# Even chunks of a mixture of experts made by VectorE from PSUM, odd ones with one GpSimd product; an output projection taken one tile later

**Profiler page.** One profiled execution on the slowest core, in us unless ns is written; L12 is line 12 of the kernel. 1 busy time (PEld: TensorE's weight loads), 2 busy tenths in 40 slices (PEclk: granted clock), 3 DMA queues, 4 the chain that ended last, 5 costly groups with the idle time before them and its releaser, 6 DMA issues. The chain is left out here.

```text
span 3029.0 us, 44581 instructions
## 1 busy us (share of the span) xinstructions
PE 2480.0 (82%) x13859; PEld 1594.6 (53%) x13859; DVE 1667.1 (55%) x4392; ACT 1050.4 (35%) x2062; POOL 1337.6 (44%) x1662
## 2 busy tenths in 40 slices
PE   0799699999999778867979959887878878748865
PEld 0477466666666445554447746554545445427333
DVE  2676433333333467764366754676667667741655
ACT  0455222222222155532235525544445444310211
POOL 0233388850000155642423326886778777710231
PEclk9899699999999879987989969998989998755775
DMA  7000000000000030001200000000000000022000
GB/s 175 1 1 1 1 1 1 0 2 0 0 0 0 0 90 2 2 1 51 62 1 1 1 1 1 1 1 1 1 0 1 1 1 1 1 56 56 0 0 28
DMA packets 48881, 41.11 MB, mean 14 GB/s; under 512 B 11681, under 2 KB 38059, under 8 KB 48715
## 3 DMA queue, kind: packets, MB, share of 16 engines
q1 hardware_dynamic: 45555, 32.69, 4.2%
q10 hardware_dynamic: 3120, 6.29, 0.6%
q0 software_dynamic: 48, 0.13, 0.0%
HBM read 36.74 MB, written 2.36 MB: 13 GB/s over the span
## 5 line engine op out<-in xcount | busy, mean ns | idle before, releaser
L1235 DVE TENSOR_TENSOR big_b<-big_b,psum 128x512 f32<-128x512 f32 x256 | 176.0, 688 | 428.8 <-PE psum L1190 373.0
L1179 PEld LDWEIGHTS psum<-big_a,big_b 128*128 128x128 f32 x2048 | 268.6, 192 | 121.5 <-issue 121.5
L1210 ACT ACTIVATE big_b<-psum 128x512 f32<-128x512 f32 x256 | 153.0, 598 | 514.4 <-PE psum L1188 514.4
L470 POOL TENSOR_TENSOR all_rstd<-all_spread,minus_half 128x4 f32 x56 | 56.4, 1041 | 554.1 <-DVE all_spread L434 554.0
L1188 PE MATMUL psum<-xnT,big_a 128*128 (+1 forms) x512 | 264.0, 597 | 9.0 <-PEq L1041 9.0
L1179 PE MATMUL psum<-big_a,big_b 128*128 128x128 f32 x2048 | 269.6, 275 | 0.0
L1190 PE MATMUL psum<-xnT,big_a 128*128 (+1 forms) x512 | 262.7, 595 | 0.0
L1888 POOL TENSOR_TENSOR big_a<-big_a 128x512 f32<-128x512 f32 x133 | 174.4, 1311 | 192.0 <-DVE big_a L1862 191.8
L738 POOL TENSOR_TENSOR big_b<-big_b 128x960 f32<-128x960 f32 x64 | 114.6, 1791 | 308.0 <-DVE big_b L712 308.0
L1637 PEld LDWEIGHTS psum<-big_b,big_a 128*128 128x128 f32 x1600 | 218.7, 206 | 48.5 <-issue 47.2
L1637 PE MATMUL psum<-big_b,big_a 128*128 128x128 f32 x1600 | 231.8, 292 | 0.0
(11 more groups left out here) (355 smaller groups left out, 5044.7 us busy)
## 6 DMA issues: line engine op xcount, KB each, us to landing
big_b<-expert_weights SPq DMA_DIRECT2D x64, 128.0 KB, 3.1
big_a<-kernel_pad SPq DMA_DIRECT2D x8, 1024.0 KB, 9.7
big_a<-in_L_ffn_w_gate_dram ACTq DMA_DIRECT2D x1, 2048.0 KB, 11.8
big_a<-in_L_ffn_w_up_dram ACTq DMA_DIRECT2D x1, 2048.0 KB, 17.2
out_dram<-x SPq DMA_DIRECT2D x8, 256.0 KB, 2.3
big_a<-in_L_ffn_down_w_dram SPq DMA_DIRECT2D x1, 1536.0 KB, 8.2
big_b<-in_ctx_dram SPq DMA_DIRECT2D x1, 1440.0 KB
wq<-in_L_xattn_Wq_dram SPq DMA_DIRECT2D x2, 256.0 KB, 4.1
```

The source lines that it names most:

```text
L1179: ins = pe.matmul(sum_bank[order.index(e) % SUMS][:, j * P:(j + 1) * P], hidden[c % HIDDEN][r, j * P:(j + 1) * P], parts[c][2][r, :], star ...
L1210: act.activation(acted[c % 2], gate_bank[c % 2][:, :], ACT.Silu).then_inc(silu_ok.sem, 1)
L1235: dve.tensor_tensor(hidden[c % HIDDEN], acted[c % 2], up_bank[c % 2][:, :], ALU.mult).then_inc(h_ok.sem, 1)
```

**Old kernel.**

| | us |
|---|---|
| median of 3 runs (lowest, highest) | 3025.91 (3025.69, 3036.37) |
| the profiled execution's own time | 3030.69 |
| its span | 3029.0 |
| PE busy (82% of the span) | 2480.0 |
| DVE busy (55%) | 1667.1 |
| POOL busy (44%) | 1337.6 |
| ACT busy (35%) | 1050.4 |

**Reference program.**

```python
# layer 1, attention of 16 heads of 8 ("attention16")
attn = softmax(clip(einsum('bhqd,bhkd->bhqk', q, k) * scale, -10000, 10000))
x = x + gate * (einsum('bhqk,bhkd->bqhd', attn, v) @ Wo + bo)
...
# layer 2, feed-forward: 8 experts (hidden 384) and a shared one (hidden 128) on normed tokens
g, u = split(normed @ gate_up_w[e].T)
y_e = (silu(g) * u) @ down_w[e].T
out = sum_e comb[:, e] * y_e + shared(normed)
...
# layer 3, attention of 4 heads of 32: of 120 scores the 32 largest stay
scores = where(vision_mask, Q @ K.T / sqrt(32), -inf)
topv, topi = top_k(scores, 32);  probs = softmax(topv)     # put back at topi, zero elsewhere
attn_mean = mean over heads;  c_t = (attn_mean @ V) * text_mask
x = layernorm(x_text) * (1 + mod_gate * scale_in) + mod_gate * shift_in   # scale, shift from c_t
```

**Change tried.** In the joined stage even chunks are made by VectorE alone: (tanh + 1) * gate straight from PSUM, then times up. For odd chunks ScalarE adds the one to tanh, and one GpSimd product is left of two. The key masks move from GpSimd to ScalarE, which now scales the keys out of PSUM; so do the negation of the maxima and the token mask of the shares, and the factor 1/4 of the mean goes into the values. The tokens are turned in another bank, and the offsets of the attention's steps are spread further. In `attention16` the output projection and its addition to `x` come one tile later, with two buffers for the mixed heads.

```diff
 # attention16
-            oT, inverse, bv_wide = cut(P), cut(P), cut(P)
+            oT, inverse, bv_wide = [cut(P) for _ in range(2)], cut(P), cut(P)
...
 # TensorE; behind = m - 1, last = m - 2, older = m - 3
-                        if 0 <= behind:
-                            project(behind)
+                        if 0 <= last:
+                            project(last)
...
 # VectorE
                         if ahead < B:
                             clip(ahead, 0)
+                        if 0 <= older:
+                            residual(older)
+                        if ahead < B:
                             clip(ahead, 1)
-                        if 0 <= behind:
+                        if 0 <= behind < B:
                             outputs(behind)
-                            residual(behind)
...
 # feed_forward2_attention3
             def on_vector(k):
-                return k % 3 == 0
+                return k % 2 == 0
...
             def tiles_at(k, o):
-                return [G * a + j for j in range(G) for a in [(k - o - 9 - 6 * j) // C - 1]
-                        if (k - o - 9 - 6 * j) % C == 0 and 0 <= a < NG]
+                return [G * a + j for j in range(G) for a in [(k - o - 12 - 6 * j) // C - 1]
+                        if (k - o - 12 - 6 * j) % C == 0 and 0 <= a < NG]
...
 # TensorE, chunk k
                             after(pe, tanh_ok, k - 1)
-                            after(pe, prod_ok, k - 1)
+                            if on_vector(k):
+                                after(pe, prod_ok, k - 1)
                             pe.matmul(gate_bank[k % 2][:, :], parts(c)[0], tokens, ...)
+                            if on_vector(k):
+                                hidden_done(pe, k - 2)
+                            else:
+                                after(pe, prod_ok, k - 1)
                             pe.matmul(up_bank[k % 2][:, :], parts(c)[1], tokens, ...)
-                        for a in groups_at(k, 3):
-                            keys(a)
+                        for a in groups_at(k, 7):
+                            turn_tokens(a)
                         for n in tiles_at(k, 3):
                             values(n)
-                        for a in groups_at(k, 6):
-                            turn_tokens(a)
-                        for a in groups_at(k, 7):
+                        for a in groups_at(k, 9):
+                            keys(a)
+                        for a in groups_at(k, 10):
                             queries(a)
                         for n in tiles_at(k, -1):
                             scores(n)
-                        for n in tiles_at(k, 6):
+                        for n in tiles_at(k, 7):
                             turn_probs(n)
-                        for n in tiles_at(k, 7):
+                        for n in tiles_at(k, 8):
                             mix(n)
-                        for n in tiles_at(k, 8):
+                        for n in tiles_at(k, 9):
                             film_products(n)
...
 # ScalarE
                     def keys(a):
                         act.wait_ge(*k_made(a + 1))
-                        after(act, k_ok, 4 * a)
-                        act.copy(k_plain, a_bank[:, 0:GK]).then_inc(plain_ok.sem, 1)
+                        after(act, s_made, 4 * a)
+                        for h in range(HEADS3):
+                            ins = act.activation(kT[:, h, :], a_bank[:, 0:GK], ACT.Copy, scale=head_masks[:, h:h + 1])
+                        ins.then_inc(k_ok.sem, 1)
...
                     def exponentials(n):
...
+                        act.mul(minus_max, best[:, 0, :, 0], -1.0).then_inc(negated_ok.sem, 1)
+                        act.wait_ge(*negated_ok(n + 1))
...
+                    def shares(n):
+                        act.wait_ge(*inverse_ok(n + 1))
+                        after(act, mean_steps, 2 * n - 1)
+                        act.activation(share, total, ACT.Copy, scale=tokmask[:, n:n + 1]).then_inc(share_ok.sem, 1)
...
-                            act.copy(product[k % 3], gate_bank[k % 2][:, :]).then_inc(gate_ok.sem, 1)
+                            if not on_vector(k):
+                                act.copy(product[k % 3], gate_bank[k % 2][:, :]).then_inc(gate_ok.sem, 1)
                             act.activation(acted[k % 3], gate_bank[k % 2][:, :], ACT.Tanh, scale=0.5).then_inc(tanh_ok.sem, 1)
+                            if not on_vector(k):
+                                act.wait_ge(*tanh_ok(k + 1))
+                                act.activation(acted[k % 3], acted[k % 3], ACT.Copy, bias=1.0).then_inc(plus_ok.sem, 1)
...
 # VectorE
-                        then(dve.reciprocal(total, total))
-                        then(dve.tensor_scalar(total, total, 1.0 / HEADS3, None, ALU.mult))
-                        dve.tensor_scalar(share, total, tokmask[:, n:n + 1], None, ALU.mult).then_inc(share_ok.sem, 1)
+                        dve.reciprocal(total, total).then_inc(inverse_ok.sem, 1)
...
                             if on_vector(k):
                                 dve.wait_ge(*tanh_ok(k + 1))
+                                dve.scalar_tensor_tensor(out=product[k % 3], in0=acted[k % 3], scalar=1.0, in1=gate_bank[k % 2][:, :], op0=ALU.add,
+                                                         op1=ALU.mult).then_inc(prod_ok.sem, 1)
                                 dve.wait_ge(*prod_ok(k + 1))
+                                dve.wait_ge(*u_made(k + 1))
                                 after(dve, d_made, k - HIDDEN + 1)
-                                dve.scalar_tensor_tensor(out=hidden[k % HIDDEN], in0=acted[k % 3], scalar=1.0, in1=product[k % 3], op0=ALU.add,
-                                                         op1=ALU.mult).then_inc(hd_ok.sem, 1)
+                                dve.tensor_tensor(hidden[k % HIDDEN], product[k % 3], up_bank[k % 2][:, :], ALU.mult).then_inc(hd_ok.sem, 1)
...
 # GpSimd
-                        pool.tensor_tensor(acted[k % 3], acted[k % 3], product[k % 3], ALU.mult).then_inc(pool_steps.sem, 1)
-                        pool.wait_ge(*pool_steps(k + 1 - vector_count(k + 1)))
-                        pool.tensor_tensor(hidden[k % HIDDEN], acted[k % 3], product[k % 3], ALU.add).then_inc(hp_ok.sem, 1)
+                        pool.tensor_tensor(hidden[k % HIDDEN], acted[k % 3], product[k % 3], ALU.mult).then_inc(hp_ok.sem, 1)
```

More of the change, by code:

```diff
@@ L783, in attention16 @@
             units = [("k", 0), ("q", 0)]
-            for m in range(-1, B + 1):
-                ahead, behind = m + 1, m - 1
+            for m in range(-1, B + 2):
+                ahead, last = m + 1, m - 2
                 if ahead < B:
@@ L789, in attention16 @@
                         units.append(("kq"[ahead % G], ahead // G + 1))
-                if 0 <= behind:
-                    units.append(("o", behind))
+                if 0 <= last:
+                    units.append(("o", last))
             copied = {"q": q_ok, "k": plain_ok, "v": v_ok, "o": x_ok}
@@ L865, in _ @@
                     queries(0)
-                    for m in range(-1, B + 1):
-                        ahead, behind = m + 1, m - 1
+                    for m in range(-1, B + 2):
+                        ahead, behind, last = m + 1, m - 1, m - 2
                         if ahead < B:
                             scores(ahead)
-                        if 0 <= behind:
+                        if 0 <= behind < B:
                             if behind == 0:
@@ L955, in outputs @@
                         dve.wait_ge(*pv_made(m + 1))
-                        after(dve, wo_made, m)
+                        after(dve, wo_made, m - 1)
                         chain.then(dve.reciprocal(inverse, oz_bank[:, P:2 * P]))
-                        dve.tensor_tensor(oT, oz_bank[:, 0:P], inverse, ALU.mult).then_inc(oT_ok.sem, 1)
+                        dve.tensor_tensor(oT[m % 2], oz_bank[:, 0:P], inverse, ALU.mult).then_inc(oT_ok.sem, 1)
                     def residual(m):
@@ L970, in _ @@
                     dve.tensor_tensor(w["bo"][:], w["bo"][:], oz_bank[:, 0:P], ALU.add).then_inc(bias_ok.sem, 1)
-                    for m in range(-1, B + 1):
-                        ahead, behind = m + 1, m - 1
+                    for m in range(-1, B + 2):
+                        ahead, behind, older = m + 1, m - 1, m - 3
                         if ahead < B:
                             clip(ahead, 0)
+                        if 0 <= older:
+                            residual(older)
+                        if ahead < B:
                             clip(ahead, 1)
-                        if 0 <= behind:
+                        if 0 <= behind < B:
                             outputs(behind)
-                            residual(behind)
+                    residual(B - 1)
                     chain_s.close(chain.n)
@@ L1547, in feed_forward2_attention3 @@
             C, S, LAG, HIDDEN = 25, E + 1, 3, 5
```

(72 more changed lines are left out.)

26 lines of the change are left out of this document (12 added, 14 removed).

**Outcome.** Run time went down by 4.5%.

The changed kernel takes 2893.45 us (median; 2890.24 to 2899.08) against 3026.78 us in runs on the same chip: a ratio of 0.9552, 95% interval 0.9533 to 0.9571. The profiled span falls from 3029.0 to 2891.6 us.

| stretch | before, us | after, us | difference |
|---|---|---|---|
| start to the first gate product of the joined stage | 1828.1 | 1816.2 | -11.9 |
| first to last gate product (200 chunks) | 784.4 | 656.2 | -128.2 |
| last gate product to the first product of the convolution | 111.7 | 112.9 | +1.2 |
| from there to the end | 304.8 | 306.3 | +1.5 |

What follows compares the result with a forecast made beforehand. The prediction took PE to pace the joined stage, though not as its only limit, with waits on a loaded GpSimd. From 3026 us it took 95 there and 25 in attention16, giving 2906 us, between 2850 and 2972.

Steps and rivals of the forecast that it cites:

- I take 95 us: Joined stage: most of PE's 127 us of waits for GpSimd's mean and the normalised tokens should go, perhaps 95 us.
- 3.4 to 3.5 us a chunk: Joined stage: expected pace after the change, against 3.93 us before, saving 85 to 105 us.
- the even chunks' gate bank: Joined stage: VectorE now holds this bank, a new limit expected to take part of the gain.
- VectorE's busy time, forecast as unchanged: Joined stage: 33 more two-operation products of 0.87 us, three tiny operations per tile fewer, no change in sum.
- ScalarE's 30 us: Joined stage: ScalarE trades a gate copy for a plus-one and takes the masks, some 30 us more on 364.64.
- GpSimd's 215 us: Joined stage: one GpSimd product on 100 chunks instead of two on 133 removes some 215 us, and the key masks too.
- the tokens' wait, 38 us: Joined stage: 38.2 us of PE's idle time go to the normalised tokens, which wait on GpSimd's powers.
- GpSimd is late because it is loaded: Joined stage: GpSimd's load of 597.40 us makes it late, and the change cuts that load.
- The second chunk of distance: Joined stage: the turned probabilities get two chunks after the mean instead of one, counted as help without its own size.
- I take 25 us: Attention16: VectorE no longer waits 22.7 us for the output projection and PE begins the next scores earlier, 25 us saved.

**Why the prediction was right, and where its terms were off.**

**The main cause.** TensorE paces the joined stage, and it stood idle 128 of 785 us, nearly all of it once per tile for the mean that GpSimd makes of the kept probabilities (90 us) and once per group for the normalised tokens (38 us). After the change it is idle 36 of 657 us, and its products run at a granted clock of 0.97 instead of 0.92, which takes 35 us off the same work. Most of that comes from the new way of making chunks: put alone into the kernel before, it took the stage from 784.4 to 679.1 us, 105 of the 128 us. Within it, VectorE's product from PSUM, kept to every third chunk, gave 17 us; moving chunks off GpSimd and leaving it one operation on the rest gave the other 88. These prices hold in this order: taken out of the changed kernel, where other changes shorten the same waits, the relief of GpSimd's chunk work is worth 29 us (656.2 to 685.5).

How GpSimd's queue held the tile up is seen in the program and in the trace. GpSimd's mean of a tile stands at offset 5 and its fence of the next tile's scores (the mask that it adds to them) at offset -1, six chunks later: the same step, in which it may also have a chunk and the addition of an expert's sum. GpSimd's timeline (start us, length, line) around such a step, and at its end the turn of the probabilities on TensorE that needs the mean, first of a kernel whose joined stage is as before (attention16 alone changed), then of the changed kernel:

```profile
2187.22 1.27 POOL L1891 TENSOR_TENSOR big_a<-big_a 128x512 f32<-128x512 f32 x1 [0.70 <-DVE big_a L1865]
2188.56 1.62 POOL L1893 TENSOR_TENSOR big_a<-big_a 128x512 f32<-128x512 f32 x1
2190.14 0.98 POOL L1937 TENSOR_TENSOR wq<-wq,big_a 128x480 f32<-128x480 f32 x1
2191.20 0.69 POOL L1939 TENSOR_TENSOR wq<-wq 128x240 f32<-128x240 f32 x1
2191.97 0.44 POOL L1942 TENSOR_TENSOR wq<-wq 128x120 f32<-128x120 f32 x1
2192.36 1.21 POOL L1933 TENSOR_TENSOR big_a<-big_a 128x480 f32<-128x480 f32 x1
2193.53 1.27 POOL L1900 TENSOR_TENSOR x<-x,big_a 128x512 f32<-128x512 f32 x1
...
2192.46 0.47 PE L1684 MATMUL psum<-ident,wq 128*120 128x128 f32 x1 [4.91 <-POOL wq L1942]
```

```profile
2140.29 1.27 POOL L1910 TENSOR_TENSOR big_a<-big_a 128x512 f32<-128x512 f32 x1 [3.83 <-DVE big_a L1890]
2141.51 1.69 POOL L1917 TENSOR_TENSOR x<-x,big_a 128x512 f32<-128x512 f32 x1
2143.38 0.99 POOL L1948 TENSOR_TENSOR wq<-wq,big_a 128x480 f32<-128x480 f32 x1 [0.18 <-ACT big_a L1773]
2144.45 0.69 POOL L1950 TENSOR_TENSOR wq<-wq 128x240 f32<-128x240 f32 x1
2145.22 0.49 POOL L1953 TENSOR_TENSOR wq<-wq 128x120 f32<-128x120 f32 x1
2145.67 1.20 POOL L1944 TENSOR_TENSOR big_a<-big_a 128x480 f32<-128x480 f32 x1
...
2146.50 0.27 PE L1680 MATMUL psum<-ident,wq 128*120 128x128 f32 x1
```

In the old form a chunk's 2.9 us stand ahead of the mean's 2.3 us and the fence's 1.2 us, with no gap, and TensorE stands idle for 4.91 us until the mean is there. The maxima on VectorE wait for the fence, and the next products for VectorE. In the changed form one product of 1.3 us is left of the chunk. In this step the 1.7 us addition of an expert's sum stands ahead of the mean as well, but the engine had been idle for 3.83 us before, and TensorE, which turns the probabilities two chunks after the mean and not one, doesn't wait. Over all tiles whose mean falls in the stage, GpSimd worked on average 5.0 us without a gap (of 0.15 us or more) just ahead of a mean in the kernel before, 1.0 us with the new chunks alone and 0.6 us in the changed kernel; the mean began 2.4, 1.1 and 0.7 us after the shares (the inverse sums by which it weighs the heads) were ready.

**The joined stage, "I take 95 us".** The mechanism held and the size was too small: 128 us. The prediction set the stage at 3.4 to 3.5 us a chunk; it came to 3.28 (656.2/200). The idle time fell by 93 us, about the 95 of 127 that were taken. What the sum left out is the clock: with less idle time it rose from 0.92 to 0.97, and the same products took 35 us less. VectorE was expected to take part of the gain through the even chunks' gate bank; that wait is 2.1 us. VectorE's busy time, forecast as unchanged, fell by 24 us: the three tiny operations that left it had taken 43 us (10.2 + 6.5 + 26.4), more than its added products cost (206 us of chunk products against 195), and its new product took 684 ns where 866 were assumed. ScalarE's 30 us (27 measured) and GpSimd's 215 us and the masks (253 together) were right.

The prediction also laid all of the tokens' wait, 38 us, to GpSimd's powers, which VectorE needs to normalise them. VectorE stood idle for these powers for 12.7 us before and for 0.2 us after the change, while TensorE's wait for the tokens fell only to 26.7 us. So most of it doesn't come from the powers directly, and what makes the rest no run here takes apart.

The total came out near (120 us forecast, 133 measured) partly by luck: the stage gave 33 us more than was taken and attention16 12 us less.

**"GpSimd is late because it is loaded".** True of the kernel before, but not the only remedy. With GpSimd's full chunk load put back into the changed kernel, every third chunk on VectorE and two operations on the others, it still took 0.966 of the time before, and its joined stage was 99 us shorter than before. The masks and small scalings off GpSimd and VectorE, the tokens' other bank and order, and the distances together gave 70 us with the chunks made wholly as before (784.4 to 714.0), and only 23 on top of the new ones (679.1 to 656.2). The two halves shorten the same waits, so 105 and 70 make 128.

**The second chunk of distance** between a tile's mean and the turn of its probabilities, which the prediction counted as help, gained nothing in the two kernels in which it was tried by itself. Alone, with the tokens one chunk later too, it made the kernel before slower (1.003): the wait for the mean fell from 90 to 54 us, but the tokens then waited 37 us for the bank shared with the film products, and VectorE 108 us for GpSimd's fence (73 before). Taken out of the changed kernel it left the time at 0.953, no worse than with it. With the chunks made as before in the changed kernel it may help: 7.2 us of GpSimd's work stand ahead of a mean there, more than before, and yet TensorE waits 44.5 us for the means instead of 90. That kernel was not tried without it.

**Attention16, "I take 25 us".** VectorE's wait for the output projection, which was to be saved, went (22.7 to 1.9 us), but the stage gained 13 us; with attention16 alone changed the kernel took 0.9958 (0.9946 to 0.9971) of the time before. The step that failed is that the wait would turn into time one for one: VectorE waits 10 us longer for the next scores, and TensorE, which no longer waits 31.5 us for VectorE's product, now waits 16.6 us for the projection's bank before it makes its values.

**What stays open.** Masks and small scalings alone gave 16 us and distances alone none; with the tokens' bank and order they gave 70. Which of bank, order and distance makes up the difference wasn't tried.

The Trainium skill, GPSIMD Engine Reference, section 4.1, advises VectorE for elementwise work on a tile and puts GpSimd at about half its speed with two inputs. The trace agrees: one 128x512 product took 1286 ns on GpSimd and 687 on VectorE. The runs price the work taken out of GpSimd's queue; what the difference in speed adds to it, none of them separates.

**What to carry to other kernels.**

In a software pipeline with fixed offsets, look for the step in which one in-order engine has a chunk, the end of one tile and the start of the next: its length, and the distance to the step that needs its result, say more of what the pacing engine waits for than the engine's busy share. A wait named in the trace may have several sufficient cures, and their gains don't add; test each half alone before it is credited. More distance in the pipeline can gain nothing: here it cut one wait, and others at a shared bank and in a queue behind it took its place.

**What the hardware showed that was not expected.**

A wait of TensorE costs more than its length. In the changed kernel TensorE had been busy at a clock of 1.00, then stood idle 4.03 us for the tokens, and ran the next stretch at 0.50, the lower of its two levels (1.2 of 2.4 GHz); a pair of gate products (L1699) there took 1.91 us, where it had taken 1.02. It was so after each of the six waits of 3.87 to 4.57 us for the tokens in that stage. Windows of that kernel: length, busy time (instructions) of TensorE, its weight load, VectorE, ScalarE and GpSimd, granted clock, DMA share, GB/s:

```profile
2140.00:2149.00 9.00, 9.00 (x41) 5.40 (x39) 8.60 (x28) 4.69 (x13) 7.21 (x7) 1.00 0.00 1
2149.00:2154.00 5.00, 0.97 (x4) 0.59 (x4) 4.88 (x17) 2.99 (x8) 3.50 (x4) 0.83 0.00 0
2154.00:2158.00 4.00, 4.00 (x15) 3.13 (x14) 3.71 (x22) 0.76 (x2) 1.26 (x1) 0.50 0.00 0
```

With the turned probabilities and the tokens put back one chunk earlier in the changed kernel TensorE is idle as long (36.5 us against 35.6), but in waits of at most 2.8 us instead of 4.6; its clock is 0.99 instead of 0.97, and the stage 6.5 us shorter in the trace.

A VectorE operation on 128x4 values with a scalar from SBUF (the token mask of the shares) took 825 ns on average in the kernel before (229 to 1312, median 1190); the same on ScalarE takes 300 ns.

GpSimd's work also lengthened VectorE's. The two-operation product with both inputs in SBUF took 693 ns in each of the 23 cases in which no GpSimd operation was running at its start, and 957 on average in the 44 others. The new one, with the gate from PSUM, took 683 or 684 on average either way.
